# A transformer stack on eight Trainium2 cores: which queue issues the pack transfers, and what the preparation waits for

## The chip, the cores and the metric

The kernel runs on the 8 cores of one Trainium2 chip. The cores exchange nothing. A pair of cores works on one of the four batches: both compute the attention and feed-forward stages on the whole sequence, and each makes half of the output columns of the last stage. The metric is the device time of the slowest core in microseconds. Before the change it is 1014.11 us, the median of 3 runs (1010.78 to 1014.37).

## The reference, cut to what matters

```python
x = x + _L0_xattn_ref(_layernorm(x), ctx_512, ...)   # causal self attention + cross attention over 1601 tokens
x = x + _L0_ffn_ref(_layernorm(x), ...)               # two layers of local attention and feed-forward
x = x + _L1_xattn_ref(_layernorm(x), ctx_512, ...)    # cross attention over 1601 tokens
x = x + _L1_ffn_ref(_layernorm(x), ...)               # mixture of 8 experts, top 2
```

In the first part, with q, k, v of 16 heads of 16 columns each (T = 512, C = 256):

```python
att = jnp.einsum('bhqd,bhkd->bhqk', q, k) * scale
att = jnp.where(causal[None, None], att, -jnp.inf)
y = jnp.einsum('bhqk,bhkd->bhqd', jax.nn.softmax(att, axis=-1), v)
attc = jnp.einsum('bhqd,bhkd->bhqk', qc, kc) * scale
y = y + jnp.einsum('bhqk,bhkd->bhqd', jax.nn.softmax(attc, axis=-1), vc)
```

## The kernel before, in words

The program runs the four parts one after the other. The change touches the two attention parts, "first" (self and cross attention together) and "last" (the late cross attention). Each is a preparation (`prepare`, L342) and an attention proper (`attend`, L529).

**Splitting and packing.** Queries and keys are kept as three bfloat16 parts whose sum is the float32 value. A `Splitter` (L221) makes them unit by unit: part a on ScalarE, the remainder on VectorE, part b on ScalarE or GpSimd, part c on GpSimd. Then SyncE writes the unit to DRAM (`spill`, L270). A unit's buffer comes round again after a ring of 8 units (preparation) or 4 (beside the attention), and `spilled_by` (L233) names the semaphore and count that say that a unit has landed. From DRAM the parts come back in another layout (`pack`, L203): a pack is the three leading rows (LEAD) or the three other rows (REST) of the queries or keys of one half of the heads, and consists of 6 DMAs. A self pack or a query pack moves 64 KB in a DMA, a pack of cross or late keys 200 KB.

**Preparation of the first part.** Ten units: self queries and keys of half 0, the same of half 1, four chunks of cross keys of half 0, cross queries of half 0 and of half 1. SyncE spills them in order; after the spill of unit `at_once + 2`, that is unit 3, it waits for units 0 and 1 and issues their LEAD packs. Behind the last spill it waits for all of the last eight spills to land (L439). Then the block ends and the attention begins. The remaining packs are listed in `setup["packs"]`. The preparation of the last part has two units (late queries, half 0 and 1).

**Attention.** The groups are (attention, four heads): 4 of self attention with 4 key tiles each, then 4 of cross attention with 13, so 68 steps; in the last part 52 steps. A step of a group is one key tile. TensorE makes 4 scores a step (`score`, L842), ScalarE their exponentials (L748), TensorE the sums weighed with them two steps later (`weigh`, L863; three PSUM banks hold scores, so TensorE is at most three scores ahead). The exponentials need the largest score of each query: TensorE computes the scores of the leading rows ahead of time ("looks", L834), VectorE takes their maxima (L773), GpSimd splits them, TensorE turns them ("mx" jobs, L900), ScalarE copies them into `m_rows` (L729), and SyncE writes these maximum rows into the query tile (L649). Step -1 holds the looks of group 0 and some more, and its mx job. The first look of a half of the heads waits for its LEAD packs, the first score for its REST packs and the group's maximum rows. In step 3 of the first part the looks turn to the cross attention. Two PSUM slots serve looks, mx jobs and the work of `beside` (values of the cross attention in steps 0 to 7, its keys of half 1 in steps 8 to 12, then late keys and values), in one order.

**SyncE's order.** In step -1 it issues 6 packs of the list and in each later step 2, ahead of everything else of the step (L634). At step 4 come the projection's loads (L638), in the last part from step 6 on every third step one prefetch of the expert weights (L639; four small loads, then eight of 1 MB), then the maximum rows, the spills of `beside`, and for cross keys of half 1 two steps behind their last unit a wait for the spills and two packs (L653). Last in a step is `turn_sums` (L618): the sums of a finished group go to a tile "den", VectorE inverts it (L782), and it is spread again over the rows.

```python
                for _ in range(6 if s == -1 else 2):
                    if setup["packs"]:
                        pack(sp, *setup["packs"].pop(0))
```

Of the kernel before, what the change touches and what calls it, by code (L numbers as in the profile page):

```python
# [29 lines left out]
B, T, C = 1, 512, 256  # L30
NT = T // P
CT = C // P
# [188 lines left out]
class Splitter:  # L221


    def __init__(self, nc, ph, sems, units, name, ring=SPLIT_RING):

        self.nc, self.units, self.ring = nc, units, ring
        widest = max(n for _, _, _, n, _ in units)
        self.parts = ph.sb(f"{name}_parts", [P, self.ring, 3, widest], BF16)
        self.rest = ph.sb(f"{name}_rest", [P, 2, widest])
        self.part_a, self.part_r, self.part_b, self.part_c = (sems.sem(f"{name}_part_{s}") for s in "arbc")  # L230
        self.spilled = [sems.sem(f"{name}_spilled{i}") for i in range(self.ring)]

    def spilled_by(self, u):  # L233

        return self.spilled[u % self.ring], 16 * (u // self.ring + 1)

    def first(self, act, u, bank):
# [104 lines left out]
def prepare(nc, k, ph, ps, x_b, a, attentions, cross, ctxT, setup):  # L342
# [5 lines left out]
    with Phase(nc, f"{ph.name}_prep") as own:  # L348
        sb = own.sb
        xn, xnT = sb("xn", [P, NT, C]), sb("xnT", [P, CT, T])  # L350
        stats, mv = sb("stats", [P, NT, 6]), sb("mv", [P, NT, 2])
# [53 lines left out]
        jobs = Jobs(ph, order, list(range(8)), ps, f"{ph.name}_prep")  # L405
        split = Splitter(nc, own, ph, units, "first", min(len(units), PREP_RING))

        with nc.Block(no_gpsimd_drain=True) as block:
            @block.sync
            def _(sp):  # L410
# [19 lines left out]
                now = [task for task in tasks if task[0] is attentions[0][0] and task[2] == 0]  # L430
                at_once = max(last_unit[task] for task in now)
                for u in range(len(units)):
                    split.spill(sp, u)
                    if u == min(at_once + 2, len(units) - 1):
                        for v in range(max(0, at_once - split.ring + 1), at_once + 1):
                            sp.wait_ge(*split.spilled_by(v))
                        for it, kind, c in now:
                            pack(sp, it, kind, c, LEAD)
                for u in range(max(0, len(units) - split.ring), len(units)):  # L439
                    sp.wait_ge(*split.spilled_by(u))  # L440
                first = now + [(it, "k", 0) for it in keys_stored]
                then = [task for task in [(it, "k", 1) for it in keys_stored] + tasks if task not in now]
                setup["packs"] = [(*task, REST) for task in first] + [(*task, rows) for c in range(len(then)) for task in [then[c]]
                                                                      for rows in (LEAD, REST)]

# [83 lines left out]
def attend(nc, k, ph, ps, attentions, x_b, wo, bo, setup, ctxT=None, beside=()):  # L529
# [46 lines left out]
    for b, more in enumerate(beside):  # L576
# [5 lines left out]
        for i, job in enumerate(extra):  # L582
            s = lo + i * (hi - lo) // len(extra)
            at_step[s].append((job, "dve" if job[0] == "k" else "act"))
            if job[0] == "k":
                at, cols = it.kchunks[job[3]]
                unit_of[job] = len(units)
                units.append((it.kspill, job[2], at, cols, w["bk"][:, job[2]:job[2] + 1]))
                if more["pack"] and job[3] == it.NCH - 1:
                    packs[s + 2].append((it, job[2], unit_of[job]))  # L590
    if units:
        split = Splitter(nc, ph, ph, units, "beside")
    for n in range(NGR):
# [21 lines left out]
    with nc.Block(no_gpsimd_drain=True) as block:  # L615
        @block.sync
        def _(sp):
# [14 lines left out]
            for s in range(-1, STEPS):  # L632

                for _ in range(6 if s == -1 else 2):  # L634
                    if setup["packs"]:
                        pack(sp, *setup["packs"].pop(0))
                if s == NT:
                    setup["loads"](sp)  # L638
                if s > NT and s % 3 == 0 and setup["prefetch"]:  # L639
                    dst, src, done = setup["prefetch"].pop(0)  # L640
                    with nc.allow_non_contiguous_dma(reason="small columns"):
                        sp.dma_start(dst, src).then_inc(done, 16)
                for job, _ in at_step[s]:
# [7 lines left out]
                    elif job in unit_of:  # L651
                        split.spill(sp, unit_of[job])
                for it, c, last in packs.get(s, ()):  # L653
                    for u in range(max(0, last - SPLIT_RING + 1), last + 1):
                        sp.wait_ge(*split.spilled_by(u))
                    for rows in (LEAD, REST):
                        pack(sp, it, "k", c, rows)
                for n in range(NGR):
# [59 lines left out]
        def _(act):  # L718
# [12 lines left out]
            def take_sums(n):  # L731
# [3 lines left out]
                nc.scalar.activation(sums[:], ps[:, AV_BANK, :], ACT.Copy).then_inc(sums_out, 1)  # L735

            for job, who in at_step[-1]:
                take(job)
            for s in range(STEPS):
                n, kt = steps[s]  # L740
# [11 lines left out]
                for job, _ in at_step[s]:  # L752
                    take(job)
            act.wait_ge(av_mm, STEPS)
            act.wait_ge(normed, NGR - 1)
# [1321 lines left out]
```

## Time and profile before

| | us |
|---|---|
| median of 3 runs | 1014.11 |
| the profiled execution, own time | 1018.21 |
| its span, slowest core (core 6) | 1016.6 |
| spans of all cores | 998.9 to 1016.6 |
| granted TensorE clock, mean of a core | 0.859 to 0.875 |
| busy, core 6: TensorE / VectorE / ScalarE / GpSimd | 777.1 / 456.5 / 439.9 / 175.7 |
| first matmul of the first attention | 61.89 |
| first matmul of the third part (local layers) | 354.8 |
| start of the last part's preparation | 699.4 |
| start of the experts | 927.2 |

The page shows one execution on its slowest core; its own time lies 1.6 us above its span and 4.1 us above the median of the runs. Times in rows are microseconds from the span's start. SPq is SyncE's queue: its rows are DMA issues, whose duration is that of the issue, not of the transfer. The bracket at the end of a row is the idle time of the engine before it, and what ended that. All transfers of the kernel are issued by SyncE.

### The profile page before, as it was taken

Reading aid. Unit: us, or ns where it says so; the run is one execution under the profiler, and the core shown is the slowest. Engines: PE = TensorE matmul, PEld = TensorE weight load, DVE = VectorE, ACT = ScalarE, POOL = GpSimd, SP = SyncE. Lnnn points to the kernel's source line nnn. Section 1 sums busy time; section 2 is a strip of 40 time slices with the busy share of each in tenths; the row PEclk is TensorE's granted clock in tenths of the full one; section 3 lists DMA queues with packets and bytes.
Section 4 is the critical chain, followed back from the end, with each engine's and each line's share of the span. In section 5 each row is a group of like instructions: output and inputs, shape, how many; then the busy total and the mean of one; then the engine's idle time right before and its main releaser. Section 6 shows DMA issues by size and latency. Waiting matters only on the chain. (4 is left out here: it accounts for less than half of the span.)

```text
span 1016.6 us, 15812 instructions; the slowest of 8 cores (998.9 to 1016.6 us)
## 1 busy us (share of the span) xinstructions
PE 777.1 (76%) x4615; PEld 382.5 (38%) x4615; DVE 456.5 (45%) x784; ACT 439.9 (43%) x894; POOL 175.7 (17%) x241
## 2 busy tenths in 40 slices
PE   4538687699999872867776778756448998997998
PEld 3313232122222441344444434445111222235898
DVE  2236576577730152524253254223488887103411
ACT  1502244467688422325525435511005776881121
POOL 3411022122121032400050051011100010112200
PEclk7856787899999985878998997979656999997899
DMA  6668512811000075000000000004790034504200
GB/s 131 140 118 124 88 32 62 109 50 37 28 15 12 2 196 172 1 3 4 3 1 3 4 1 3 3 4 67 133 131 18 4 24 159 180 12 116 72 1 12
DMA packets 65984, 57.82 MB, mean 57 GB/s; under 512 B 26513, under 2 KB 56846, under 8 KB 65902
## 3 DMA queue, kind: packets, MB, share of 16 engines
q1 hardware_dynamic: 65902, 56.80, 27.5%
q8 instruction: 42, 0.69, 0.3%
q14 instruction: 40, 0.33, 0.1%
HBM read 45.19 MB, written 8.41 MB: 53 GB/s over the span
## 5 line engine op out<-in xcount | busy, mean ns | idle before, releaser
L773 DVE TENSOR_REDUCE first_mx<-first_ps 128x2 f32<-128x1024 f32 (+4 forms) x136 | 144.2, 1096 | 70.9 <-PE first_ps L834 38.9
L748 ACT ACTIVATE first_prob<-first_ps 128x512 f32<-128x512 f32 (+4 forms) x272 | 136.6, 562 | 84.8 <-PE first_ps L860 43.8
L773 DVE TENSOR_REDUCE last_mx<-last_ps 128x2 f32<-128x1024 f32 (+1 forms) x104 | 117.1, 1179 | 32.8 <-PE last_ps L834 32.6
L748 ACT ACTIVATE last_prob<-last_ps 128x512 f32<-128x512 f32 (+1 forms) x208 | 112.0, 599 | 39.9 <-PE last_ps L857 39.1
L1690 PE MATMUL local_ps<-local_hnT,local_w 128*128 128x256 f32 (+1 forms) x192 | 51.9, 423 | 26.2 <-ACT local_gel L1446 25.4
L857 PE MATMUL last_ps<-last_late_qpack,last_late_kpack 112*128 112x512 bf16 (+1 forms) x208 | 67.7, 400 | 3.1 <-DMA last_late_qpack<-last_m_rows 2.5
L857 PE MATMUL first_ps<-first_cross_qpack,first_cross_kpack 112*128 112x512 bf16 (+1 forms) x208 | 66.7, 392 | 2.0 <-ACT first_prob L748 1.8
L834 PE MATMUL last_ps<-last_late_kpack,last_late_qpack 48*128 48x512 bf16 (+1 forms) x256 | 45.0, 406 | 21.4 <-DVE last_mx L773 19.0
L834 PE MATMUL first_ps<-first_cross_kpack,first_cross_qpack 48*128 48x512 bf16 (+1 forms) x256 | 39.6, 358 | 27.9 <-DVE first_mx L773 12.3
L872 PE MATMUL last_ps<-last_prob,all_late_vals 128*17 128x256 f32 (+3 forms) x560 | 59.8, 500 | 1.1 <-ACT last_sums L735 0.9
L1672 PE MATMUL local_ps<-local_wqkv,local_hT 128*128 128x512 f32 x96 | 50.9, 670 | 12.3 <-DVE local_by_cos L1520 7.0
L872 PE MATMUL first_ps<-first_prob,first_cross_vals 128*17 128x512 f32 (+2 forms) x536 | 58.2, 508 | 0.2
L1619 PE MATMUL local_ps<-local_kz,local_qT 128*128 128x512 f32 (+1 forms) x64 | 38.6, 693 | 16.3 <-PEq L99 16.3
L1690 PEld LDWEIGHTS local_ps<-local_hnT,local_w 128*128 128x128 f32 (+1 forms) x192 | 36.2, 197 | 37.6 <-issue 31.7
L857 PEld LDWEIGHTS first_ps<-first_cross_qpack,first_cross_kpack 112*128 112x128 bf16 (+1 forms) x208 | 18.2, 99 | 69.2 <-issue 64.3
L1557 DVE SCALAR_TENSOR_TENSOR local_hid<-local_ps,local_b,local_gel 128x256 f32<-128x256 f32 (+1 forms) x24 | 11.6, 483 | 72.5 <-ACT local_gel L1446 58.2
L857 PEld LDWEIGHTS last_ps<-last_late_qpack,last_late_kpack 112*128 112x128 bf16 (+1 forms) x208 | 17.1, 99 | 71.0 <-issue 68.8
L1468 DVE TENSOR_REDUCE local_nmx<-local_ps 128x2 f32<-128x512 f32 (+1 forms) x32 | 19.8, 619 | 49.6 <-PE local_ps L1621 49.4
L1402 ACT ACT_TABLE_LOAD x16 | 20.5, 1283 | 47.6 <-DVE local_nmx L1468 47.6
L1402 ACT ACTIVATE local_prob<-local_ps,local_nmx 128x256 f32<-128x256 f32 (+1 forms) x64 | 28.0, 444 | 24.1 <-DVE local_nmx L1468 14.7
L1367 POOL TENSOR_SCALAR local_veps<-local_mv 128x1 f32<-128x1 f32 x8 | 1.8, 227 | 196.4 <-DVE local_mv L1578 196.4
L1412 ACT ACTIVATE local_probT<-local_ps 128x512 f32<-128x512 f32 (+1 forms) x32 | 17.3, 542 | 37.7 <-PE local_ps L1630 37.7
(305 smaller groups left out, 1199.9 us busy)
## 6 DMA issues: line engine op xcount, KB each, us to landing
tail_w<-in_L_ffn_W SPq DMA_DIRECT2D x8, 1024.0 KB, 9.2
first_cross_kpack<-cross_kspill SPq DMA_DIRECT2D x24, 200.1 KB, 10.3
last_late_kpack<-late_kspill SPq DMA_DIRECT2D x24, 200.1 KB, 11.2
moe_w<-in_L_ffn_W SPq DMA_DIRECT2D x8, 512.0 KB, 7.9
local_wqkv<-in_L_ffn_wqkv SPq DMA_DIRECT2D x2, 1536.0 KB, 8.5
local_w<-in_L_ffn_w SPq DMA_DIRECT2D x2, 1364.0 KB
late_kspill<-first_beside_parts SPq DMA_DIRECT2D x6, 300.8 KB, 5.0
first_rden<-first_den_spill SPq DMA_DIRECT2D x28, 64.0 KB, 2.2
```

Of the source, the lines that this page charges most:

```text
L748: nc.scalar.activation(prob[0:rows, i % PROBS, q0:T], ps[0:rows, SCORE_BANK + i % S2_RING, q0:T], ACT.Exp, scale=SCALE).then_inc(exp_done, 1)
L773: nc.vector.tensor_reduce(out, src, AX_X, ALU.max).then_inc(jobs.taken["dve"], 1)
L834: ins = nc.tensor.matmul(jobs.two_banks(job)[:, odd, to:to + cols], it.qpack[rows, h, t * P:(t + 1) * P], it.kpack[rows, h, at:at + cols], ...
L857: ins = nc.tensor.matmul(out[:, q0:T], it.kpack[0:ROWS, g * HG + m, at:at + rows], it.qpack[0:ROWS, g * HG + m, q0:T], start=True, stop=no ...
L872: ins = nc.tensor.matmul(ps[32 * j:32 * j + D + 1, AV_BANK, q0:q_to], it.vals[0:rows, kt, g * HG + j, :], prob[0:rows, (HG * s + j) % PROB ...
L1402: ins = nc.scalar.activation(prob[:, u % P_RING, m, c0:2 * P], ps[:, u % S_RING, m * 2 * P + c0:(m + 1) * 2 * P], ACT.Exp, bias=nmx[:, u, ...
L1412: nc.scalar.activation(probT[:, u % 2, :, c0:2 * P], ps[:, PT_BANK + u % 2, :].rearrange("p (m c) -> p m c", c=2 * P)[:, :, c0:2 * P], ACT ...
L1468: nc.vector.tensor_reduce(nmx[:, u], ps[:, u % S_RING, :].rearrange("p (m c) -> p m c", c=2 * P)[:, :, c0:2 * P], AX_X, ALU.max, negate=Tr ...
L1557: ins = nc.vector.scalar_tensor_tensor(out=hid[0:rows, t, :], in0=bank[0:rows, 0:HTOK], scalar=b1[0:rows, layer(prev), 0, t:t + 1], in1=ge ...
L1619: nc.tensor.matmul(out, qT[:, n, w * P:(w + 1) * P], kz[:, 2 * n:2 * n + 2, (w - 1) * P + c0:(w + 1) * P], start=True, stop=False)
L1672: ins = nc.tensor.matmul(bank, hT[:, c, t * P:(t + 1) * P], wqkv[:, layer(ahead), c, part * INNER:(part + 1) * INNER], start=(c == 0), sto ...
L1690: ins = nc.tensor.matmul(bank[0:rows, 0:HTOK], w1[:, layer(prev), c, col:col + rows], hnT[:, c, :], start=(c == 0), stop=(c == CT - 1))
```

## The change

The preparation packs the self queries and keys of half 0 as soon as they are spilled (LEAD after unit 2, REST after unit 3) and waits at its end only for the self units. SyncE issues the self packs of half 1 in step -1. The cross packs go to ScalarE, one a step, and so do the packs of half 1 of the cross keys (one step later than before) and the prefetch. ScalarE waits for all spills of the preparation before step 0. In the last part SyncE issues the REST packs of half 0 in step -1, and ScalarE the four packs of half 1 in steps 0 to 3. The `Splitter` is made earlier, with the number of its units; this moves no work.

```diff
@@ Splitter
+    def all_spilled(self, engine):
+        for u in range(max(0, self.n_units - self.ring), self.n_units):
+            engine.wait_ge(*self.spilled_by(u))
@@ prepare, SyncE
+                lead_at = min(at_once + 1, len(units) - 1)
                 for u in range(len(units)):
                     split.spill(sp, u)
-                    if u == min(at_once + 2, len(units) - 1):
-                        for v in range(max(0, at_once - split.ring + 1), at_once + 1):
+                    if u == lead_at:
+                        for v in range(at_once + 1):
                             sp.wait_ge(*split.spilled_by(v))
                         for it, kind, c in now:
                             pack(sp, it, kind, c, LEAD)
-                for u in range(max(0, len(units) - split.ring), len(units)):
-                    sp.wait_ge(*split.spilled_by(u))
+                    if u == lead_at + 1:
+                        for it, kind, c in now:
+                            pack(sp, it, kind, c, REST)
+                for task in tasks:
+                    if task[0] is attentions[0][0]:
+                        sp.wait_ge(*split.spilled_by(last_unit[task]))
...
-                setup["packs"] = [(*task, REST) for task in first] + [(*task, rows) for c in range(len(then)) for task in [then[c]]
-                                                                      for rows in (LEAD, REST)]
+                later = [(*task, rows) for task in then for rows in (LEAD, REST)]
+                if cross is None:
+                    setup["packs_now"], setup["packs"] = [(*task, REST) for task in first], later
+                else:
+                    setup["packs_now"] = [task for task in later if task[0] is not context]
+                    setup["packs"] = [task for task in later if task[0] is context]
@@ attend
-                    packs[s + 2].append((it, job[2], unit_of[job]))
+                    packs[s + 3].append((it, job[2], unit_of[job]))
@@ attend, SyncE
-                for _ in range(6 if s == -1 else 2):
-                    if setup["packs"]:
-                        pack(sp, *setup["packs"].pop(0))
+                if s == -1:
+                    for task in setup["packs_now"]:
+                        pack(sp, *task)
                 if s == NT:
                     setup["loads"](sp)
-                if s > NT and s % 3 == 0 and setup["prefetch"]:
...
-                for it, c, last in packs.get(s, ()):
...
@@ attend, ScalarE
+            def bulk(s):
+
+                if setup["packs"]:
+                    pack(act, *setup["packs"].pop(0))
+                elif s > NT and s % 3 == 0 and setup["prefetch"]:
+                    dst, src, done = setup["prefetch"].pop(0)
+                    with nc.allow_non_contiguous_dma(reason="small columns"):
+                        act.dma_start(dst, src).then_inc(done, 16)
+                for it, c, last in packs.get(s, ()):
+                    for u in range(max(0, last - SPLIT_RING + 1), last + 1):
+                        act.wait_ge(*split.spilled_by(u))
+                    for rows in (LEAD, REST):
+                        pack(act, it, "k", c, rows)
+
             for job, who in at_step[-1]:
                 take(job)
+            setup["spilled"](act)
             for s in range(STEPS):
...
                 for job, _ in at_step[s]:
                     take(job)
+                bulk(s)
```

## Rows read from the trace of the kernel before

**Rows 1.** SyncE's own waits, 30 to 400 us: total us, times, longest

```profile
SPq L440 <- DMA cross_kspill<-first_prep_first_parts: 9.6, 4, 3.1
...
SPq L272 <- POOL first_prep_first_parts L268: 9.0, 3, 6.4
...
SPq L440 <- DMA cross_qspill<-first_prep_first_parts: 2.0, 2, 1.5
```

**Rows 2.** Timeline, preparation and first matmul of the attention: start, us, engine, line, operation

```profile
39.17 2.88 SPq L210 DMA_DIRECT2D first_self_qpack<-self_qspill  x6
...
44.98 2.81 SPq L273 DMA_DIRECT2D cross_kspill<-first_prep_first_parts  x4
...
47.88 1.70 SPq L273 DMA_DIRECT2D cross_qspill<-first_prep_first_parts  x2
...
61.89 0.58 PE L913 MATMUL first_ps<-all_onesb,all_sum_rows 128*128 128x128 bf16 x4 [20.32 <-PEq L408]
```

**Rows 3.** Timeline of SyncE's queue, step -1

```profile
79.01 2.49 SPq L649 DMA_DIRECT2D first_self_qpack<-first_m_rows  x4
81.54 5.73 SPq L210 DMA_DIRECT2D first_cross_kpack<-cross_kspill  x12
```

**Rows 4.** Timeline of TensorE, first score and first cross look

```profile
85.14 0.63 PE L857 MATMUL first_ps<-first_self_qpack,first_self_kpack 112*128 112x512 bf16 x1
...
106.76 1.04 PE L834 MATMUL first_ps<-first_cross_kpack,first_cross_qpack 48*128 48x512 bf16 x4 [4.29 <-DMA first_cross_qpack<-cross_qspill]
```

**Rows 5.** Timeline of ScalarE, value take of step 0; exponentials of step 4

```profile
92.37 0.66 ACT L337 ACTIVATE first_cross_vals<-first_ps 128x256 f32<-128x256 f32 x2 [2.23 <-PE first_ps L328]
...
115.48 1.65 ACT L748 ACTIVATE first_prob<-first_ps 128x512 f32<-128x512 f32 x3
```

**Rows 6.** Timeline of SyncE's queue, around step 12 to 17

```profile
166.69 0.57 SPq L273 DMA_DIRECT2D cross_kspill<-first_beside_parts  x1
...
176.66 5.50 SPq L210 DMA_DIRECT2D first_cross_kpack<-cross_kspill  x12
...
185.26 2.47 SPq L622 DMA_DIRECT2D first_den<-first_sums  x4
```

**Rows 7.** DMA issues: a spill of cross keys, KB, us to landing

```profile
cross_kspill<-first_beside_parts SPq DMA_DIRECT2D x1, 298.5 KB, 5.3
```

**Rows 8.** Timeline of ScalarE, steps 16 and 17

```profile
171.53 2.07 ACT L748 ACTIVATE first_prob<-first_ps 128x512 f32<-128x512 f32 x4 [1.30 <-PE first_ps L857]
176.74 1.57 ACT L748 ACTIVATE first_prob<-first_ps 128x512 f32<-128x512 f32 x3 [3.13 <-PE first_ps L857]
```

**Rows 9.** Timeline of VectorE, reciprocal of group 3

```profile
200.54 0.25 DVE L782 RECIPROCAL first_den<-first_den 128x16 f32<-128x16 f32 x1 [9.59 <-DMA first_den<-first_sums]
```

**Rows 10.** Timeline of TensorE, before and behind the stall

```profile
184.41 1.05 PE L872 MATMUL first_ps<-first_prob,first_cross_vals 128*17 128x512 f32 x8
...
201.56 0.61 PE L834 MATMUL first_ps<-first_cross_kpack,first_cross_qpack 48*128 48x512 bf16 x2 [8.41 <-DVE first_beside_rest L250]
...
203.50 1.76 PE L872 MATMUL first_ps<-first_prob,first_cross_vals 128*17 128x512 f32 x8
```

**Rows 11.** Busy time in a stretch: PE, PEld, DVE, ACT, POOL, PEclk, DMA share, GB/s

```profile
765.00:770.00 5.00, 2.92 (x11) 0.67 (x10) 5.00 (x5) 0.00 (x0) 0.05 (x1) 0.50 0.35 80
```

**Rows 12.** Timeline of ScalarE, last attention: steps 0, 4, and two later steps

```profile
770.49 2.06 ACT L748 ACTIVATE last_prob<-last_ps 128x512 f32<-128x512 f32 x4 [10.27 <-PE last_ps L857]
...
782.77 1.57 ACT L748 ACTIVATE last_prob<-last_ps 128x512 f32<-128x512 f32 x3 [0.46 <-PE last_ps L857]
...
876.50 4.36 ACT L748 ACTIVATE last_prob<-last_ps 128x512 f32<-128x512 f32 x8 [0.28 <-PE last_ps L857]
```

**Rows 13.** Timeline of SyncE's queue, one weight load

```profile
827.30 8.57 SPq L642 DMA_DIRECT2D tail_w<-in_L_ffn_W  x1
```

**Rows 14.** Tile of the last query packs: ns min/median/max of one issue

```profile
L210 SPq DMA_DIRECT2D last_late_qpack<-late_qspill x24: 303/426/2261, 720.6 to 743.5; - x24
```

**Rows 15.** Timeline of TensorE, the wait for maximum rows

```profile
846.34 1.13 PE L857 MATMUL last_ps<-last_late_qpack,last_late_kpack 112*128 112x512 bf16 x3 [2.46 <-DMA last_late_qpack<-last_m_rows]
```

More of the change, by code:

```diff
@@ L221, with __init__ @@
 class Splitter:
-    def __init__(self, nc, ph, sems, units, name, ring=SPLIT_RING):
-        self.nc, self.units, self.ring = nc, units, ring
-        widest = max(n for _, _, _, n, _ in units)
+    def __init__(self, nc, ph, sems, n_units, widest, name, ring=SPLIT_RING):
+        self.nc, self.n_units, self.units, self.ring = nc, n_units, None, ring
         self.parts = ph.sb(f"{name}_parts", [P, self.ring, 3, widest], BF16)
@@ L349, in prepare @@
         sb = own.sb
+        n_units = sum(CT * (1 + it.NCH) for it, _, fresh in attentions if fresh)
+        n_units += cross[0].NCH + CT if cross is not None else CT * len(attentions)
+        split = Splitter(nc, own, ph, n_units, max(T, KEY_CHUNK), "first", min(n_units, PREP_RING))
         xn, xnT = sb("xn", [P, NT, C]), sb("xnT", [P, CT, T])
@@ L405, in prepare @@
         jobs = Jobs(ph, order, list(range(8)), ps, f"{ph.name}_prep")
-        split = Splitter(nc, own, ph, units, "first", min(len(units), PREP_RING))
+        assert len(units) == n_units
+        split.units = units
+        setup["spilled"] = split.all_spilled
         with nc.Block(no_gpsimd_drain=True) as block:
@@ L589, in attend @@
                 if more["pack"] and job[3] == it.NCH - 1:
-                    packs[s + 2].append((it, job[2], unit_of[job]))
+                    packs[s + 3].append((it, job[2], unit_of[job]))
     if units:
-        split = Splitter(nc, ph, ph, units, "beside")
+        split = Splitter(nc, ph, ph, len(units), max(u[3] for u in units), "beside")
+        split.units = units
     for n in range(NGR):
@@ L632, in _ @@
             for s in range(-1, STEPS):
-                for _ in range(6 if s == -1 else 2):
-                    if setup["packs"]:
-                        pack(sp, *setup["packs"].pop(0))
+                if s == -1:
+                    for task in setup["packs_now"]:
+                        pack(sp, *task)
                 if s == NT:
                     setup["loads"](sp)
-                if s > NT and s % 3 == 0 and setup["prefetch"]:
-                    dst, src, done = setup["prefetch"].pop(0)
-                    with nc.allow_non_contiguous_dma(reason="small columns"):
-                        sp.dma_start(dst, src).then_inc(done, 16)
                 for job, _ in at_step[s]:
@@ L652, in _ @@
                         split.spill(sp, unit_of[job])
-                for it, c, last in packs.get(s, ()):
[L654 to L657, printed above, removed]
                 for n in range(NGR):
```

## The prediction

> **What bounds the kernel now.** I began with the spans of the cores (nearly equal, clocks nearly equal, so the change must be judged inside one core), then the page's slices: no engine is full in the first 350 us, and TensorE is full only in the second half of the last attention. So I looked for gaps, and for who ends them: SyncE's own waits, then the timelines.
>
> The preparation of the first attention ends late. SyncE issues its last spill at 49.6 us [rows 2], waits 9.6 + 2.0 = 11.6 us for the cross spills to land [rows 1], and only then does TensorE begin the attention, at 61.89 [rows 2]. SyncE next issues 36 self packs in about 17 us; the maximum rows of group 0 follow at 79.01, the cross packs at 81.54 [rows 3]. The first score comes at 85.14, right behind the looks of step -1 [rows 4]. In step 3 TensorE stands still until 106.76 for the leading rows of the cross queries [rows 4]. Later VectorE waits 9.59 us for the den transfer of group 3, and TensorE 8.41 us behind it [rows 9, 10]. In the last attention a look stage bound by VectorE (5.00 of 5 us busy) comes first, and then steps in which ScalarE is nearly as full as TensorE [rows 11, 12].
>
> **Part by part.** The sum is against the profiled execution: span 1016.6, own time 1018.2 us; that is 4.1 us above the median of 1014.1, and I carry the difference over to the median.
>
> 1. *The preparation waits for no cross spill.* The 11.6 us go. The preparation's 12 leading packs (5.7 us of issue, from 39.17) move ahead of the fourth spill, where SyncE waited 6.4 us for GpSimd [rows 1, 2], and the 12 packs of the other rows take their old place, so the spills from 44.98 on [rows 2] keep their times. Attention starts at 61.89 - 11.6 = 50.3. What is late next are the looks of step -1: 85.14 - 61.89 = 23.2 us [rows 2, 4], so the first score comes at 73.5. SyncE has 24 packs left, 24 x 0.47 = 11.3 us, done at 61.6; the maximum rows, which waited for the queue until 79.01, go out at about 65. That is 11.6 us won so far.
>
> 2. *Cross packs on ScalarE.* They now follow the tasks of steps 0 to 5, one pack (6 issues) a step. The value take of step 0 comes 92.37 - 85.14 = 7.2 us after the first score [rows 4, 5], so at 80.8, where SyncE issued the first cross pack at 81.54 before. The first cross look in step 3 needs both packs' key rows and the leading query rows behind them: 106.76 - 81.54 = 25.2 us [rows 3, 4]. By the same price it comes at 106.0. So of 11.6 us only 0.8 is left; the rest is given back as a longer wait of TensorE in step 3. Ends: 11.6 kept, nothing kept. I take **-0.8**, as the row of the transfers themselves is the nearest.
>
> 3. *What the issues cost ScalarE.* No row shows a DMA issued by ScalarE. SyncE's cost 5.73 / 12 = 0.478 us each [rows 3], so 2.9 us a pack. Below, all may hide (0); above, all may be exposed. Steps 0 to 2 lie ahead of the wait of step 3 and cost nothing while that wait lasts; without it they would cost some 3 us. The three packs behind it could cost 3 x 2.9 = 8.6. The next exponentials start on ScalarE at once after its task [rows 5], but TensorE is up to three scores ahead and VectorE sets the pace of the looks: I take **+1.5**.
>
> 4. *Cross keys, half 1.* 12 issues on ScalarE behind step 15, and ahead of them a wait for the last spill, issued at 166.69 and landing 5.3 us later, 172.0 [rows 6, 7]. Then 5.5 us of issue, to 177.5. Queued behind are the exponentials of step 16, which began at 171.53: +6.0, of which the 3.13 us of idle time before the next ones take up half [rows 8]. **+3.0** (0 to 6).
>
> 5. *The den transfer of group 3.* Before, it was issued at 185.26 behind 12 packs of 200 KB that SyncE had issued from 176.66 [rows 6], and landed at 200.5. Now the packs are on another queue and 4.7 us earlier. If nothing but the earlier start helped, it would land 200.5 - 4.7 = 195.8, against VectorE's arrival at 191 + 3 = 194. I take the whole stall as gone: -8.4, and -1.3 for the slow matmuls behind it (a weigh of 1.76 us where the same takes 1.05 [rows 10]; the scores likewise): **-9.7** (-5 to -10).
>
> 6. *Last attention, four packs on ScalarE in steps 0 to 3.* Its preparation is unchanged: it still waits for both its spills, and the look stage is VectorE's [rows 11]. From step 0 at 770.49 to step 4 at 782.77 are 12.3 us, with four sets of exponentials of 2.06 us [rows 12]. With 4 x 2.9 = 11.5 us of issues ScalarE needs 8.2 + 11.5 = 19.7: +7.4 if nothing overlaps but the idle time. A pack can start while the last exponential (2.06 / 4, some 0.5) runs, -2.1, and a little is caught up later: **+5.0** (0 to 11.5).
>
> 7. *Prefetch on ScalarE.* 12 issues, 5.7 us, from step 6 to 39. ScalarE has 0.46 us of idle time before a step's exponentials while looks run, but only 0.28 in two steps later on [rows 12]: **+1.0** (0 to 5.7). One issue of a weight load took 8.57 us on SyncE, right behind the small columns [rows 13]; three steps (8 us) now lie between these two. A stall of this kind, or of the 2.26 us that a query pack met [rows 14], would now stop exponentials.
>
> 8. *What SyncE's freedom gives.* The long issue held back the maximum rows of group 2, and TensorE waited 2.46 us at 846.34 and ran slow matmuls behind it [rows 15]: -2.5 - 1.5 = **-4.0** (0 to -4).
>
> Sum: -0.8 + 1.5 + 3.0 - 9.7 + 5.0 + 1.0 - 4.0 = -4.0 us; 1018.2 becomes 1014.2, and the median 1010.
>
> **A rule against the change.** A small transfer came 9.59 us late behind big ones of its own queue [rows 6, 9]. The Trainium skill, DMA: Bandwidth & Descriptors, section "Issuing engines are not separate DMA queues", says that transfers started by different engines run on the same 16 DMA engines, and that a second issuer saves only issue time; by that the -9.7 and -4.0 come from earlier issue alone. The same page, "Queues, rings and completion order", has each DMA engine take turns between queues packet by packet; by that they are whole.
>
> **Rivals.**
> - *B, the start is kept.* If the cross rows land sooner with a queue of their own, the wait of step 3 shrinks and 10.8 us stay won, less 3 for the packs of steps 0 to 2: 1010 - 7.8 = 1002. Against it: the DMA engines' time between 81.5 and 106.8 was that of the same bytes.
> - *C, the issues hide.* If ScalarE issues while earlier exponentials are still queued, +10.5 falls to +0.5: 1000. Against it: no issue of a query pack took SyncE less than 0.30 us [rows 14], and a pack is six.
> - *D, slower: ScalarE becomes the bound of the last attention.* Its place is steps 0 to 3 and every third step behind; its price is the full 11.5 + 5.7 instead of 5.0 + 1.0: 1010 + 11.2 = 1021. For it: ScalarE's 0.28 us of idle time in 4.6 [rows 12]. My sum exposes 0.17 of the 0.478 us of each of these 36 issues; from 0.42 on the kernel is over 0.5% slower.
> - *E, a second queue gives no relief.* A remainder of 2 us and the slow matmuls (1.3) stay at the den transfer, and the gain of point 8 may halve: 1013. The rule above would have it so.
> - *F, the change doesn't do what it says.* The attention begins earlier, but the self packs of half 1 lie behind six spills in SyncE's queue, and looks 17 to 20, the maximum rows and all that follows slip by some 5 us: 1015.
>
> **How the numbers follow.** About 0.5% (5 us) is what a measurement of this kernel can tell from no change: 1009 to 1019. The forecast (0.40, own range 1005 to 1016) puts 0.16 below 1009 and 0.24 within. B 0.13 and C 0.12 are faster, D 0.17 slower, E 0.10 and F 0.08 within. Faster 0.16 + 0.13 + 0.12 = 0.41; same 0.24 + 0.10 + 0.08 = 0.42; slower 0.17. The range runs from C's 1000 to D's 1021, since both hold unknown costs of one issue.
>
> **What would show it.** Right: TensorE's first matmul of the attention near 50 us, the first score near 73.5, but the first cross look still near 106 with a wait of over 10 us; ScalarE's issues near 0.48 us each; the reciprocal of group 3 with under 2 us of wait; five microseconds lost between steps 0 and 4 of the last attention; no wait for maximum rows there. Wrong: a first cross look before 100 us (B), steps 0 to 3 of the last attention of 3 us as before (C), or steps of 5 us and longer stages behind them (D).

## The result, and the profile after

The changed kernel takes 1025.74 us (median of 4 runs, 1023.61 to 1026.34) against 1014.24 for the kernel before beside it: ratio 1.0112, 95% interval 1.0079 to 1.0145. It is slower by 11.5 us, where the prediction had 1010 with a range up to 1021. Some executions of every kernel here are slowed on one die, and the ratios leave these out, while the medians of the experiments further down hold all runs. The profiled execution has a span of 1024.3 us on core 5 and an own time of 1025.8.

I began with one table that tells in which stage the time went. It is worked out from the timelines of all eight cores: for each core the first matmul of each stage, then the length of each stage, then the median over the cores.

| stage, us (median of 8 cores) | before | after |
|---|---|---|
| span's start to first cross look | 105.6 | 107.0 |
| to first cross score | 63.5 | 64.3 |
| to the first matmul of the local part | 184.1 | 191.6 |
| local part | 341.0 | 340.1 |
| preparation and looks of the last attention | 70.5 | 70.4 |
| last attention, first score to experts | 156.6 | 158.5 |

In kernels that leave the local part alone it took 337.1 to 341.0 us, so a few microseconds of a whole time are noise; the stages of the attention repeat more closely. So 7.5 of some 10.5 us are lost between the first cross score and the local part, where the prediction had counted a gain (its points 4 and 5, -6.7 together). The other stages stand near the forecast.

The start. Timelines of SyncE's queue, ScalarE's queue and TensorE, first attention, kernel after; the columns are start and length in us, engine, line, operation, count, and in brackets the idle time before it:

```profile
53.45 0.58 PE L938 MATMUL first_ps<-all_onesb,all_sum_rows 128*128 128x128 bf16 x4 [12.06 <-PEq L416]
...
67.74 2.46 SPq L663 DMA_DIRECT2D first_self_qpack<-first_m_rows  x4
...
76.71 0.63 PE L882 MATMUL first_ps<-first_self_qpack,first_self_kpack 112*128 112x512 bf16 x1
...
84.38 2.34 ACTq L210 DMA_DIRECT2D first_cross_kpack<-cross_kspill  x5
...
90.13 2.40 ACTq L210 DMA_DIRECT2D first_cross_kpack<-cross_kspill  x5
...
95.43 2.49 ACTq L210 DMA_DIRECT2D first_cross_qpack<-cross_qspill  x5
98.08 0.28 ACT L772 ACTIVATE first_prob<-first_ps 128x128 f32<-128x128 f32 x1 [2.38 <-issue]
...
109.44 1.04 PE L859 MATMUL first_ps<-first_cross_kpack,first_cross_qpack 48*128 48x512 bf16 x4 [14.38 <-DMA first_cross_qpack<-cross_qspill]
```

Against [rows 2 to 4] the attention begins 8.4 us earlier, the first score comes 8.4 us earlier and the maximum rows 11.3, but the first cross look comes 2.7 us later, behind a wait of 14.38 us. (The other cores began at 50.1 to 52.4 and looked at 105.9 to 108.2.) On all eight cores that wait is for the leading query rows, which are issued behind 2.4 MB of key rows. One issue on ScalarE takes 2.34 / 5 = 0.47 us, like SyncE's.

The place of the loss. The same kind of rows around step 15:

```profile
170.18 3.57 SPq L640 DMA_DIRECT2D first_den<-first_sums  x4
173.75 5.76 ACTq L210 DMA_DIRECT2D first_cross_kpack<-cross_kspill  x12
175.31 0.34 SPq L643 DMA_DIRECT2D first_den_spill<-first_den  x1
179.67 2.08 ACT L772 ACTIVATE first_prob<-first_ps 128x512 f32<-128x512 f32 x4 [6.62 <-issue]
180.41 0.59 PE L882 MATMUL first_ps<-first_cross_qpack,first_cross_kpack 112*128 112x512 bf16 x1 [5.21 <-ACT first_prob L772]
184.72 1.70 SPq L648 DMA_DIRECT2D first_rden<-first_den_spill  x4
196.58 1.26 POOL L679 TENSOR_TENSOR first_y<-first_sums,first_rden 128x512 f32<-128x512 f32 x1 [27.15 <-DMA first_rden<-first_den_spill]
197.94 0.60 ACT L744 ACTIVATE first_sums<-first_ps 128x512 f32<-128x512 f32 x1 [12.40 <-POOL first_y L679]
198.68 1.91 PE L897 MATMUL first_ps<-first_prob,first_cross_vals 128*17 128x512 f32 x8 [10.43 <-ACT first_sums L744]
```

Read from the bottom. TensorE stands 10.43 us for ScalarE's copy of the sums of group 3, ScalarE 12.40 for GpSimd's division of group 2, and GpSimd for the reciprocals of group 2. These were issued at 184.72, because the spill ahead of them, 8 KB issued at 175.31, had not landed before. The 12 DMAs of 200 KB had gone out from 173.75. ScalarE's issues hold TensorE up as well: it stands 5.21 us for the exponentials of step 16, which started behind them. The DMA issues say the same, kernel after and kernel before, 173 to 197 and 174 to 201 us (KB each, median us from issue to landing):

```profile
first_cross_kpack<-cross_kspill ACTq DMA_DIRECT2D x12, 200.1 KB, 10.7
first_rden<-first_den_spill SPq DMA_DIRECT2D x4, 64.0 KB, 10.5
...
first_den_spill<-first_den SPq DMA_DIRECT2D x1, 8.0 KB, 9.3
```

```profile
first_rden<-first_den_spill SPq DMA_DIRECT2D x4, 64.0 KB, 2.1
first_den<-first_sums SPq DMA_DIRECT2D x4, 2.0 KB, 13.4
first_den_spill<-first_den SPq DMA_DIRECT2D x1, 8.0 KB, 1.4
```

Before, SyncE's own order put the packs behind the reciprocals of group 2: these landed in 2.1 us, and the small transfer that met the packs was the den transfer of group 3 (13.4). After, that one is free, and the two of group 2, which both lie on the chain, meet them instead.

Where the 8 KB lost their time is in the DMA queues of the kernel after (q10 is ScalarE's, q1 SyncE's; packets, MB, share of the 16 engines), first from the issue of the spill to 179.5 us, then from 179.5 to 182.5:

```profile
q10 hardware_dynamic: 237, 0.62, 97.9%
```

```profile
q10 hardware_dynamic: 155, 0.40, 100.6%
q1 hardware_dynamic: 144, 0.01, 9.0%
```

For 4.2 us the engines were full of ScalarE's packets and ran none of SyncE's. Then all 144 of the spill ran, within 3 us, and it counted as landed some 2 us later (175.31 + 9.3 = 184.6). In the kernel with the packs four steps later (below) the same 144 packets ran within 1.5 us of their issue, with none of ScalarE's beside them.

The last attention, ScalarE and its queue, kernel after:

```profile
778.25 2.32 ACT L772 ACTIVATE last_prob<-last_ps 128x512 f32<-128x512 f32 x4 [10.27 <-PE last_ps L882]
779.99 2.78 ACTq L210 DMA_DIRECT2D last_late_kpack<-late_kspill  x6
782.87 1.58 ACT L772 ACTIVATE last_prob<-last_ps 128x512 f32<-128x512 f32 x3 [2.30 <-issue]
...
796.08 3.71 ACT L772 ACTIVATE last_prob<-last_ps 128x512 f32<-128x512 f32 x7 [2.07 <-PE last_ps L897]
```

Steps 0 to 3 take 796.08 - 778.25 = 17.8 us where [rows 12] show 12.3: +5.5. No wait for maximum rows [rows 15] is left.

### The profile page after: what moved, and what is told of

Its sections match the earlier page's. It is cut to its first block and busy times, and to the rows that moved or that the text cites. A ratio compares the mean times of both kernels' runs of the same rounds, so it can differ in the third digit from the quotient of the medians.

```text
span 1024.3 us, 15818 instructions; the slowest of 8 cores (1012.8 to 1024.3 us)
## 1 busy us (share of the span) xinstructions
PE 781.0 (76%) x4615; PEld 383.3 (37%) x4615; DVE 456.6 (45%) x784; ACT 439.1 (43%) x894; POOL 175.4 (17%) x241
## 5 line engine op out<-in xcount | busy, mean ns | idle before, releaser
L1715 PE MATMUL local_ps<-local_hnT,local_w 128*128 128x256 f32 (+1 forms) x192 | 54.1, 437 | 26.3 <-ACT local_gel L1471 25.4
```

The costliest lines, as they stand in the source:

```text
L1715: ins = nc.tensor.matmul(bank[0:rows, 0:HTOK], w1[:, layer(prev), c, col:col + rows], hnT[:, c, :], start=(c == 0), stop=(c == CT - 1))
```

## The experiments

Theory T1: the loss is the bulk in flight; small transfers of the chain wait behind it, whatever queue or engine issued it, and the change only moved which ones. Rival T2: the loss is what ScalarE pays for issuing. Both can hold in part. The kernels ran on several chips, so each ratio is to runs of the kernel before on the same chip, and the times in microseconds, which are medians, differ from chip to chip. "Off" is the difference between the ratio and the 1.0112 of the kernel after, times 1014.2 us. With the intervals of both ratios such a difference is known to some 4 to 6 us, so each run is read by its stages too.

**Half-1 packs back on SyncE.**
```diff
-                    packs[s + 3].append((it, job[2], unit_of[job]))
+                    packs[s + 2].append((it, job[2], unit_of[job]))
...
+                for it, c, last in packs.get(s, ()):
...
+                        pack(sp, it, "k", c, rows)
```


> The kernel after, with one part undone: the cross packs of half 1 (12 issues, 2.4 MB) go out on SyncE again, two steps behind their unit and behind turn_sums of group 2, as before. Theory T1 (the bulk on ScalarE's queue overtakes the small den transfers of group 2): the den spill of group 2 lands within about 3 us of its issue instead of 9, VectorE's wait of 12.5 us and TensorE's of 10.4 us for the sums of group 3 go, and so do the 6.6 us that the exponentials of step 16 stand behind the issues; the old stall at the reciprocal of group 3 (9.6 us on VectorE) comes back. Net between -5 and -14 us: 1012 to 1021. Rival T2 (the 12.5 us wait has another cause, and only ScalarE's own issue time costs): the wait for the sums of group 3 stays over 8 us, the time falls by 3 to 6 us only.

Measured 1.0013 (0.9978 to 1.0047), 1016.6 us: 1.0112 - 1.0013 is 0.99%, 10.0 us off. The stage from cross score to local part is 184.7 again (191.6 in the kernel after), which is 6.9 of them. The wait for the sums is gone and the old one is back, VectorE's timeline:

```profile
199.63 0.25 DVE L807 RECIPROCAL first_den<-first_den 128x16 f32<-128x16 f32 x1 [8.52 <-DMA first_den<-first_sums]
```

T2's sign, a wait for the sums that stays, did not come. Its bound of 3 to 6 us is passed by the ratio, though not by more than the interval allows.

**The last attention's packs back on SyncE.**
```diff
-                    setup["packs_now"], setup["packs"] = [(*task, REST) for task in first], later
+                    setup["packs_now"], setup["packs"] = [(*task, REST) for task in first] + later, []
```


> The kernel after, with one part undone: the four late packs of the last attention go out on SyncE in step -1 again, none on ScalarE. Term 6 of the prediction: steps 0 to 3 take 12.3 us again instead of 17.8, and 5 us come off the time (1020 to 1021). Rival (the prediction's D, ScalarE bound for the whole stage): more than 8 us come off, 1017 or less. If SyncE's long issue returns, a wait of 2 us for maximum rows comes back and 3 us come off.

Measured 1.0064 (1.0034 to 1.0094), 1020.8 us: 4.9 us off. First score to experts takes 154.1 us, against 158.5 with the packs on ScalarE, on the median core. This is term 6, near its size; by the stage's 4.4 us, rival D's 8 us and more are out.

**The preparation change alone, all issues on SyncE.** Cross packs two a step from step 0, half-1 packs, late packs and prefetch as before.
```diff
+                if s == 0:
+                    setup["spilled"](sp)
+                if s >= 0:
+                    for _ in range(2):
+                        if setup["packs"]:
+                            pack(sp, *setup["packs"].pop(0))
```


> The kernel before, with the preparation change alone: attention starts without waiting for the cross spills, but cross packs, half-1 packs, late packs and prefetch are all issued by SyncE (two cross packs a step from step 0). By step 2 of the prediction the first score comes at 74 to 77 us but the first cross look stays at 105 to 108, the gain is given back as TensorE's wait in step 3, and the time is the kernel before's within 3 us (1011 to 1017). Rival B (the start is kept): first cross look before 100, time 1004 or less.

Measured 0.9845 (0.9786 to 0.9905), 999.7 us: 15.7 us below the kernel before. My expectation was wrong: I had taken the first cross look to stay, though nothing holds SyncE's packs at 81 us once its queue is free. Its timelines (core 1, SyncE's queue and TensorE):

```profile
68.78 5.54 SPq L210 DMA_DIRECT2D first_cross_kpack<-cross_kspill  x12
74.37 5.56 SPq L210 DMA_DIRECT2D first_cross_qpack<-cross_qspill  x12
...
92.79 0.73 PE L859 MATMUL first_ps<-first_cross_kpack,first_cross_qpack 48*128 48x512 bf16 x4 [0.45 <-DVE first_mx L798]
```

The packs go out 12.8 us earlier than [rows 3] show, and the look comes at 92.79. (On six of the cores it still waits 1.3 to 2.8 us for a DMA; the median look is at 92.7.) So the start alone is worth some 15 us, 12.9 of them by the first cross look, which is what rival B had said. The change put the packs behind ScalarE's step 0.

**Leading rows first, still on ScalarE.**
```diff
-                    setup["packs"] = [task for task in later if task[0] is context]
+                    setup["packs"] = sorted((task for task in later if task[0] is context), key=lambda t: (t[2], t[3]))
```


> The kernel after, with the cross packs on ScalarE sorted so that the leading rows of the keys and of the queries go in steps 0 and 1, and the other rows behind them. If the other rows of the keys, issued ahead of the leading query rows, are what the first cross look waits for, it comes 5 us earlier (103 to 105 on the profiled core instead of 109.4) and 3 to 5 us of that reach the end (1021 to 1023). Rival (the transfers themselves need their 25 us whatever their order, or the looks behind wait for the rest of the rows instead): first cross look earlier, first cross score as before, time within 2 us of the kernel after's 1025.7.

Measured 1.0016 (0.9991 to 1.0041), 1014.6 us: 9.7 us off, twice what I expected. The median first cross look is at 97.1 (107.0 after). The other key rows, 6 x 200 KB, had stood ahead of the leading query rows. So the 25.2 us from the first pack to the look, which the prediction carried over, were a matter of order and not what the leading rows need.

**Half-1 packs on ScalarE, four steps later.**
```diff
-                    packs[s + 3].append((it, job[2], unit_of[job]))
+                    packs[s + 7].append((it, job[2], unit_of[job]))
```


> The kernel after, with one number changed: the 12 half-1 packs stay on ScalarE, but four steps later (behind step 19 instead of 15), when the den transfers of groups 2 and 3 have landed. Theory T1 (the 2.4 MB of packs hold up the small den spill and reciprocals of group 2 on the shared DMA engines): the spill of group 2 lands within 3 us, TensorE's wait of 10.4 us for the sums of group 3 goes, no stall comes back at the reciprocal of group 3, the 6 us of exponentials behind the issues stay but move to step 20; 8 to 12 us come off, 1014 to 1018 in the after kernel's scale of 1025.7. Rival T2 (what costs is that ScalarE issues them, wherever): the time stays within 3 us of 1025.7.

Measured 0.9978 (0.9931 to 1.0024): 13.6 us off (8 to 12 expected). The stage from cross score to local part takes 179.7 us, 11.9 less than in the kernel after. This run separates the theories, since ScalarE issues the same 12 packs. Its timelines show both queues and who waits:

```profile
173.38 0.34 SPq L643 DMA_DIRECT2D first_den_spill<-first_den  x1
174.92 1.70 SPq L648 DMA_DIRECT2D first_rden<-first_den_spill  x4
...
187.00 6.98 ACTq L210 DMA_DIRECT2D first_cross_kpack<-cross_kspill  x12
194.13 2.08 ACT L772 ACTIVATE first_prob<-first_ps 128x512 f32<-128x512 f32 x4 [6.78 <-issue]
197.59 0.34 SPq L643 DMA_DIRECT2D first_den_spill<-first_den  x1
209.64 1.70 SPq L648 DMA_DIRECT2D first_rden<-first_den_spill  x4
```

With no bulk in flight the spill lands in under 1.6 us (174.92 - 173.38). The spill of group 3, issued behind the packs, takes 12 us, but the sums of group 4 are due only 13 steps later, and nobody waits. So the large part of the loss is the packs' bytes, and its price is who is next in line. T2 holds for a smaller part: ScalarE's 6.8 us of issue are as large as in the kernel after, and TensorE still stands about 5 us for the exponentials behind them.

**Prefetch alone on ScalarE**, on the kernel with the preparation alone.
```diff
-                        sp.dma_start(dst, src).then_inc(done, 16)
+                        act.dma_start(dst, src).then_inc(done, 16)
```


> The kernel of the run with the preparation change alone (ratio 0.9845), with the weight prefetch of both attentions moved to ScalarE. Term 7 of the prediction: +1.0 us (0 to 5.7), ratio 0.985 to 0.990. What is left of the difference to the kernel after when the first cross packs (9.7), the half-1 packs (10.0) and the last attention's packs (4.9) are taken off is 27.0 - 24.6 = 2.4 us; if all of that is the prefetch, the ratio is 0.987.

Measured 0.9817 (0.9757 to 0.9876), where the kernel it is built on had 0.9845 on another chip: no cost that can be told from nothing. First score to experts is 153.9 us (156.1 with it on SyncE).

**Half-1 packs split on SyncE**, on the kernel with the preparation alone.
```diff
-                    for rows in (LEAD, REST):
-                        pack(sp, it, "k", c, rows)
+                    pack(sp, it, "k", c, LEAD)
+                for it, c, last in packs.get(s - 4, ()):
+                    pack(sp, it, "k", c, REST)
```


> The kernel of the run with the preparation change alone, with the half-1 packs still on SyncE but split: the six of the leading rows at step 14 as now, the six of the other rows at step 18, behind the den transfers of group 3. Theory T1 (bytes queued ahead of a small den transfer hold it up, whoever issued them): the wait of VectorE at the reciprocal of group 3 falls to half or less (from about 7 to 10 us to under 4), and 4 to 8 us come off: ratio 0.977 to 0.981. Rival (the wait is made by something else than these packs): wait as before, ratio 0.9845 within 0.002.

Measured 0.9781 (0.9712 to 0.985), 996.7 us. The interval reaches over that of the kernel it is built on, but the stage is clear: cross score to local part takes 173.6 us, where it took 184.5. VectorE meets no wait at the reciprocal of group 3:

```profile
176.79 0.24 DVE L808 RECIPROCAL first_den<-first_den 128x16 f32<-128x16 f32 x1
```

So T1 holds on SyncE's queue too. With neither a stall at a small transfer nor an issue on ScalarE, this stage shows what each of them costs: 179.7 - 173.6 = 6.1 us for ScalarE's issues, 191.6 - 179.7 = 11.9 for the stall of group 2, and 184.1 - 173.6 = 10.5 for the old one of group 3. These differences are estimates, as the kernels differ elsewhere too: with the first cross packs back on SyncE (the next run) the stage of the kernel after is itself 1.6 us shorter.

**The first cross packs back on SyncE**, the rest of the change kept.
```diff
+                if s == 0 and name == "first":
+                    setup["spilled"](sp)
+                if s >= 0 and name == "first":
...
+                            pack(sp, *setup["packs"].pop(0))
...
-                if setup["packs"]:
+                if name == "last" and setup["packs"]:
```


> The kernel after, with one part undone: the cross packs of the first attention go out on SyncE, two a step from step 0, the rest stays on ScalarE. If the place of the issues (ScalarE reaches its first pack only behind the tasks of step 0, and the leading query rows only two steps later) is what holds the first cross look at 106 to 109 us, it comes at 92 to 95 as in the run with the preparation alone, and 10 to 14 us come off, 1012 to 1016. Rival (the bytes need their 25 us, as step 2 of the prediction took it): first cross look not before 103 and under 4 us off.

Measured 0.9905 (0.9864 to 0.9946), 1005.8 us: 21.0 us off, more than I expected. The median first cross look is at 92.0 (15.0 earlier), and the looks behind it take 60.2 us instead of 64.3. The stall of T1 is still there in full (TensorE waits 10.2 us for the sums of group 3 on its core 0), so the two losses are separate.

**The leading cross rows on ScalarE, but ahead of step 0.**
```diff
             setup["spilled"](act)
+            if name == "first":
+                for _ in range(2):
+                    pack(act, *setup["packs"].pop(0))
```
This stands on top of the sorted order above.

> The kernel after, all issues still on ScalarE, but the two packs of leading cross rows go out ahead of step 0, right behind the maximum rows of group 0, while ScalarE waits for the first scores; the others follow one a step. If only the place of these 12 issues in ScalarE's order held up the first cross look, and not the queue or the bytes, it comes at 90 to 95 us without a wait, as with SyncE, and 12 to 21 us come off the kernel after (1025.7): 1005 to 1014. Rival (ScalarE's packs land later than SyncE's whatever their place): first cross look after 97.

Measured 0.9966 (0.9934 to 0.9999), 1015.4 us: 14.8 us off. ScalarE's queue and TensorE, core 2:

```profile
64.66 2.24 ACTq L210 DMA_DIRECT2D first_cross_kpack<-cross_kspill  x4
66.93 3.18 ACTq L210 DMA_DIRECT2D first_cross_qpack<-cross_qspill  x6
76.92 0.60 ACT L775 ACTIVATE first_prob<-first_ps 128x512 f32<-128x512 f32 x1 [12.10 <-PE first_ps L888]
...
95.52 0.73 PE L862 MATMUL first_ps<-first_cross_kpack,first_cross_qpack 48*128 48x512 bf16 x4 [0.44 <-DVE first_mx L801]
```

ScalarE has 12 us of idle time there, and the issues in it cost ScalarE nothing. Their bytes do cost something: the maximum rows of group 0, which SyncE issues at the same time, take 8.6 us to land on this core (5.5 in the kernel after, core 5), TensorE waits 2.05 us for them here and 3.68 on core 3, and the first score comes 1.2 us later behind the start of the attention (median of the cores), which is T1 again. The look comes at 94.3 in the median: it was the place in ScalarE's order, not the queue. From there to the first cross score it takes 62.5 us, against 60.2 with all cross packs on SyncE: the four packs that follow one a step cost 2.3 us at most.

**Only the last attention's packs and the prefetch on ScalarE.**
```diff
-                if setup["packs"]:
+                if name == "last" and setup["packs"]:
                     pack(act, *setup["packs"].pop(0))
```
and the half-1 packs back on SyncE as in the first run.

> The kernel after with both the first cross packs and the half-1 packs on SyncE again: only the four packs of the last attention and the prefetch stay on ScalarE. If the terms add up, it stands above the run with the preparation change alone (0.9845 there) by term 6, 4.9 us, and by a prefetch that costs nothing: ratio 0.987 to 0.990. If ScalarE's issues of the last attention were hidden after all, 0.982 to 0.985; if the effects multiply, over 0.992.

Measured 0.9949 (0.9911 to 0.9987), 1012.6 us, above the 0.987 to 0.990 that the terms gave. The last attention took 163.0 us instead of the 158.5 of the kernel after. ScalarE and its queue, core 6:

```profile
781.06 0.60 ACT L779 ACTIVATE last_prob<-last_ps 128x512 f32<-128x512 f32 x1 [0.16 <-PE last_ps L889]
781.08 4.88 ACTq L764 DMA_DIRECT2D tail_wr<-in_L_ffn_Wr  x1
786.12 2.08 ACT L779 ACTIVATE last_prob<-last_ps 128x512 f32<-128x512 f32 x4 [4.46 <-issue]
```

One issue, the first of the prefetch behind the 24 of the packs, took 4.88 us (3.2 to 5.5 on the eight cores), and the exponentials stood behind it. That is the 4.5 us by which the stage is longer, the larger part of what the terms had missed (0.0064 of the ratio from the middle of the range, 6.5 us); the rest is within the interval.

**Joined.** The preparation change, the split half-1 packs on SyncE, and only the prefetch on ScalarE.
```diff
-                        sp.dma_start(dst, src).then_inc(done, 16)
+                        act.dma_start(dst, src).then_inc(done, 16)
...
-                    for rows in (LEAD, REST):
-                        pack(sp, it, "k", c, rows)
+                    pack(sp, it, "k", c, LEAD)
+                for it, c, last in packs.get(s - 4, ()):
+                    pack(sp, it, "k", c, REST)
```

> The preparation change, with all packs on SyncE, the half-1 packs split over steps 14 and 18, and only the weight prefetch on ScalarE: the two runs that came out best joined. Expected: first cross look at 90 to 95 us with no wait, no stall of VectorE or TensorE over 3 us at the den transfers of groups 2 and 3, ratio to before 0.976 to 0.981. If the split only moved a wait (the scores of half 1 then wait for the other key rows at step 42), the ratio stays at 0.982 to 0.985.

Measured 0.9723 (0.9673 to 0.9774), 991.7 us: it beats both kernels. DMA issues, its core 6, 152 to 185 us, the last number again a median:

```profile
first_cross_kpack<-cross_kspill SPq DMA_DIRECT2D x12, 200.1 KB, 7.2
...
first_rden<-first_den_spill SPq DMA_DIRECT2D x8, 64.0 KB, 2.3
...
first_den<-first_sums SPq DMA_DIRECT2D x8, 2.0 KB, 2.8
first_den_spill<-first_den SPq DMA_DIRECT2D x2, 8.0 KB, 1.4
```

The same 2.4 MB go out, in two halves, each behind a den chain that is done. The small transfers land in under 3 us in the median; the slowest, the den transfers of group 3, take 3.1 to 3.9 us on this core and up to 5.4 on another. VectorE's longest wait for a den transfer there is 3.5 us, and TensorE has none. I had expected a first cross look without a wait; on this core it waits 2.84 us for the leading query rows.

## Why the prediction was wrong, point by point

Every sign that the prediction had named for being right came, or nearly, and the time was still missed. None of its signs would have shown a stall in a new place.

1. The preparation. Right: first score at 73.4 to 76.7 (73.5 forecast).
2. The first cross look. Right in size: 107.0 in the median, 106.0 forecast, with a wait of 14 us. The reason was in part wrong, and the size in part luck: the 25.2 us were taken as the price of the transfers, but with the leading rows ahead of the others the look comes at 97.1, and with the packs issued earlier at 92 to 94. That the start is worth some 15 us if the packs go out early came from the runs.
3. ScalarE's issues in the looks. +1.5 forecast; the stage from first cross look to first cross score is 0.8 longer than before.
4. Cross keys, half 1. The cost was in the right place, and mis-sized: +3.0 forecast, where ScalarE's 6.62 us of idle time made TensorE stand 5.21 us, and the stage shows some 6.
5. **The den transfer of group 3: the step that failed.** It asked who would meet the packs less, and found group 3, rightly: that stall went. It did not ask whom the packs meet now. They left 2.9 us earlier (173.75 for 176.66), on a queue that no longer stood behind the small transfers of group 2, whose spill was issued 1.6 us later. In the kernel before, SyncE's order was a protection; the prediction moved the packs past that queue and counted only what they left behind. The old stall was worth what the prediction took it for (-10.5 by the stage, -9.7 forecast); the new one, put at nothing without a reason, costs some 11.9. Points 4 and 5 were -6.7 together, and the stage shows 6.1 + 11.9 - 10.5 = +7.5: 14.2 us, against a miss of 15.7.
6. Last attention. +5.0 forecast; +5.5 in the steps, 4.9 in the run that undoes it.
7. and 8. Prefetch and SyncE's freedom. The kernel after without the four late packs needs 154.1 us from first score to experts, the kernel before 156.6: -2.5, where +1.0 - 4.0 = -3.0 was forecast.

Of the rivals, E (a second queue gives no relief, a tenth of the chance) came nearest to the mechanism, but looked for a remainder at group 3 and had no slower kernel. D gave a time nearest to the measured one by a mechanism that the run with the late packs back rules out. B's early look was real, but not in this kernel, where the packs stood behind ScalarE's tasks. The range ended too low because no case let the packs stop another small transfer.

The rule that was weighed speaks here. The Trainium skill, DMA: Bandwidth & Descriptors, section "Issuing engines are not separate DMA queues", says that DMAs started by different engines run on the same 16 DMA engines, and that a second issuer saves only the time of issuing. By that rule, the trace agrees: 8 KB of SyncE took 9.3 us beside ScalarE's packs and 1.4 without. The Trainium skill, on the same page, section "Queues, rings and completion order", has a DMA engine take turns between queues, a whole packet at a time, where a packet may hold many descriptors. In the window of the kernel after, 960 packets of the profile in ScalarE's queue took 78.1% of 16 engines for 24 us, 0.31 us each. The spill's 144 packets are 9 for each DMA engine if they are spread evenly; with one of the others let through ahead of each, that would add an estimated 9 x 0.31 = 2.8 us. The time in which they ran, under 3 us, fits that; but 7.9 us were added in all, and 4.2 passed before the first of them ran. The measurement decides: taking turns did not shield the small transfer. What holds it before its first packet stays open.

## What to carry to other kernels

When bulk is moved to another queue, list every small transfer that was ahead of it in the old one: the old order kept it safe, and a second queue does not. Put bulk right behind a latency-bound chain of transfers that has just finished, in pieces that are through before the next chain starts. Before giving an engine the issues, look where in its program they stand: in 12 us of idle time 12 issues cost the engine nothing (though their bytes held up a small transfer), behind exponentials they cost up to all of their time, and one that comes too late gives back a start won elsewhere. And when you write down what would show a forecast right, add the waits that must not appear.

## What was unexpected of the hardware

- An issue can take long on any queue: 8.57 us on SyncE [rows 13], and on ScalarE 3.2 to 5.5 us for the first prefetch behind 24 pack issues in one kernel, 0.8 to 2.3 in another, 0.4 in a third (the kernel after: 0.44), with the same instructions ahead of it in that attention. The kernels differ in what ScalarE had issued in the first attention (none of the packs, 12, or 48 issues). Why, stays open.
- The cross looks took 63.5 us before and 64.3 after, but 60.2 where the packs went out early (medians of the cores), with the same matmuls. Windows of the kernel before (106 to 171 us) and of the preparation alone (93 to 153 us, core 1), each with 364 matmuls; the columns are the window, its length, the busy time and count of PE, PEld, DVE, ACT and POOL, the granted clock, the DMA share and GB/s:

```profile
106.00:171.00 65.00, 52.56 (x364) 19.98 (x365) 43.90 (x43) 27.02 (x68) 12.07 (x17) 0.79 0.30 56
```

```profile
93.00:153.00 60.00, 47.92 (x364) 18.84 (x363) 43.91 (x43) 26.77 (x69) 13.34 (x22) 0.89 0.23 56
```

The same matmuls took 4.6 us less at a mean granted clock of 0.89 instead of 0.79 (1 is 2.4 GHz, 0.5 the lower level of 1.2 GHz). A wait of TensorE ahead of the looks is not the whole reason. Core 3 of the kernel before had 0.89 in these looks and needed 60.2 us although TensorE had just waited 4.72 us, while core 6 with the leading rows at once had 0.70 and needed 64.7 us behind a wait of 0.23. Why the clock differs so between cores stays open.
